# Softmax shift on GpSimd with one exp per group, eight buffers of turned probabilities, unused products ahead of x, and a new order of work

## The chip, the cores and the metric

The kernel runs on one core of a Trainium2 chip. A core has TensorE (matrix products, written to PSUM), VectorE, ScalarE, GpSimd and SyncE (DMA issue), which run side by side and wait for each other through semaphores. The metric is the device time of one execution in microseconds (us), lower is better. In the views PE is TensorE's matmuls, PEld its weight loads, DVE is VectorE, ACT ScalarE, POOL GpSimd and SPq SyncE's queue.

## What is computed

One transformer layer on x of 2048 rows by 128 columns, all in float32: causal attention with 16 heads of 64, whose keys and values come through a latent of 128 columns, then a residual add and a layer norm; then a feed-forward block with FP4 quantisation (blocks of 16) of both operands, width 352, again with residual add and layer norm.

```python
latent_kv = x @ w_kv_down
kv = latent_kv @ w_kv_up            # k and v, 16 heads of 64 each
q = x @ w_q
att = softmax(where(causal, q k^T / 8, -inf))
x = layernorm(x + (att v) @ w_out)
gate, up = fp4_linear(x, w_gate), fp4_linear(x, w_up)     # 352 wide
x = layernorm(x + fp4_linear(silu(gate) * up, w_down))
```

## The kernel before

Heads go in eight pairs `p`; the two heads of a pair use the two row halves of TensorE. The 2048 query rows are 16 tiles of 128, two tiles (`GT`) to a group `g`, so eight groups. A group's scores come in chunks `c` of up to 512 keys (`n_chunks`, L59): groups 0 and 1 have one chunk, 2 and 3 two, 4 and 5 three, 6 and 7 four.

The steps of a group, by the names that the planner uses:

- `S` (TensorE, L1046, and for the mask L1051 and L1054): scores of a tile and chunk, both heads, into two banks of PSUM. `max` (VectorE, L879 or, for the last pair, L876): the negated maximum of the chunk. `exp` (ScalarE, L785): exp of the chunk with that maximum as bias, into `probs`, and the row sum; it frees the bank.
- With more than one chunk, the chunks have different maxima. `F` (VectorE, L886): the lowest negated maximum of each row. `X` (ScalarE, `factors`, L789 to L796): for each of the two tiles and two heads one exp of `lowest - negmax`, so four instructions, into `factor`. `R` (GpSimd, L693): row sums times factors. `N` (VectorE, L896 and L899): total and its reciprocal. `C` (GpSimd, L699): the scale of each chunk. `scale` (GpSimd, L713): each chunk's probabilities times its scale.
- `T` (TensorE, L1071): a unit of two key tiles of probabilities is transposed; `tcopy` (ScalarE L758 or VectorE L867) copies it to one of `UNITS` = 7 buffers `turned`. `M` (TensorE, L1089): the unit times the values, added up in `y_ps`. `T` of a unit waits until `M` of the unit seven before has run. `ycopy` (ScalarE, L838), `O` (TensorE, L1103) and `add` (VectorE, L972) bring the group through the output projection into the residual.
- `P` (TensorE, L1016) and `V` (L1028) project queries, keys and values of the next pair; `pcopy` and `vcopy` copy them out.

Each group has a place in one of four `probs` buffers (`BUFFER`, L56: groups 4 and 6 share one, 5 and 7 another); scores of a group wait until the group before in the same buffer has been transposed whole. The groups run in the order `SEQUENCE` (L43 to L47): a long group of pair p and a short one of pair p + 1 in turn, at the end the long groups of the last pair as `LAST_LONG`. Behind the groups of the last pair the feed-forward blocks follow in `LAST_ORDER`, one for each group: statistics and quantisation on VectorE (L911 to L947), GpSimd's rsqrt (L717 to L723) and last product of a quantisation (L728), two transposes (L1160, L1175), the products `up` (L1167) and `down` (L1184, L1187), silu on ScalarE (L851), which needs another function table than exp.

The order of the instructions on each engine is made at build time by `lay_out` (L332): a list scheduler that takes, of all steps that are ready, the one with the smallest start time by its own durations, plus a leaning from the table `LEAN`, plus `HOLD` where the step needs another tile mode on TensorE or another function table on ScalarE; `TURN` and `STAY` stand for a turn between `S` and `T`. All of a step's PSUM banks come from one ring of seven (`RING`). Each engine then runs its list in order.

At the start SyncE loads x in two halves (L632, L635); GpSimd makes the constants; TensorE waits for these (L1191) and transposes x (`XT`, L1112), then the latent projection (L1016 with `w_d`).

## Time and profile before

| | |
|---|---|
| median of 3 runs | 903.0 us (900.36 to 903.35) |
| the profiled execution | 900.34 us |
| its span, first to last instruction | 898.5 us |
| mean granted clock of TensorE | 0.993 |
| busy: TensorE / ScalarE / VectorE / GpSimd | 856.8 / 675.5 / 671.5 / 449.7 us |
| scores' exps on ScalarE, L785 | 640 instructions, 389.0 us |
| factor exps on ScalarE, L794 | 192 instructions, 42.9 us |
| scaling on GpSimd, L713 | 640 instructions, 392.4 us |

All come from one profiled execution, which took 900.34 us. The time that lies outside the span is 1.84 us. An engine's busy time is the union of its instructions; TensorE's matmuls are pipelined and their ends modelled, so its busy time holds some waiting too. A row of the chain of waits names the engine and line that the end of the program hung on in that stretch; "issue" is time for which no release is seen.

### The profile page before, as it was taken

How to read it: one execution, taken by the hardware profiler on the slowest of the kernel's cores; microseconds unless marked ns; L12 is line 12 of the kernel's file. 1: busy time of each engine (PE TensorE's matmuls, PEld its weight loads, DVE VectorE, ACT ScalarE, POOL GpSimd, SP SyncE). 2: the span in 40 equal slices, each digit the busy share in tenths (PEclk: the TensorE clock that was granted, in tenths of full speed). 3: DMA queues.
4: the chain of work that ended last, by engine and by line, in shares of the span. 5: the costliest groups of instructions: out<-in, count | busy, mean ns of one | idle time of the engine just before them, and what ended most of it. 6: DMA issues, size and time to landing. Idle time of an engine off the chain costs nothing.

```text
span 898.5 us, 25247 instructions
## 1 busy us (share of the span) xinstructions
PE 856.8 (95%) x10025; PEld 552.7 (62%) x10025; DVE 671.5 (75%) x1381; ACT 675.5 (75%) x2005; POOL 449.7 (50%) x816
## 2 busy tenths in 40 slices
PE   7999999999999999999999999999999999988984
PEld 3656567764766557765766566765766566655653
DVE  3887784877769975877668775887667888798875
ACT  3897885879868885888868885879768877888652
POOL 0157646345624297354624655445615771375642
PEclk9999999999999999999999999999999999999997
DMA  3000000000000000000000000000000000000000
GB/s 99 11 1 2 1 2 2 13 3 1 3 13 2 2 2 3 14 2 1 3 12 3 2 2 1 15 1 2 2 4 2 2 2 7 1 7 7 2 20 12
DMA packets 10115, 6.46 MB, mean 7 GB/s; under 512 B 784, under 2 KB 10000, under 8 KB 10000
## 3 DMA queue, kind: packets, MB, share of 16 engines
q1 hardware_dynamic: 10000, 4.85, 1.9%
q8 instruction: 81, 1.33, 0.6%
q14 instruction: 34, 0.28, 0.1%
HBM read 3.75 MB, written 1.05 MB: 5 GB/s over the span
## 4 chain that ended last, share of the span: by engine, by line
PE 84%; ACT 5%; DVE 5%; POOL 3%; issue 2%; DMA 1%; SPq 0%; ACTq 0%; POOLq 0%; DVEq 0%
PE ring L1046 26%; PE y_ps L1089 26%; PE ring L1071 16%; PE ring L1016 7%; ACT probs L785 4%; PE ring L1103 4%; PE ring L1028 3%; POOL probs L713 2%; PE ring L1187 1%; DVE negmax L879 1%; PE ring L1167 1%; DVE negmax L876 1%; DVE turned L867 1%; DMA resid<-in_L_attn_x_dram 1%; ACT ffn L801 1%
## 5 line engine op out<-in xcount | busy, mean ns | idle before, releaser
L785 ACT ACTIVATE probs<-ring,negmax 128x512 f32<-128x512 f32 (+3 forms) x640 | 389.0, 637 | 48.0 <-DVE negmax L879 40.9
L713 POOL TENSOR_SCALAR probs<-probs,scales 128x512 f32<-128x512 f32 (+3 forms) x576 | 359.3, 647 | 2.9
L879 DVE TENSOR_REDUCE negmax<-ring 128x1 f32<-128x512 f32 (+3 forms) x570 | 304.5, 603 | 25.1 <-PE ring L1046 19.2
L867 DVE COPY turned<-ring 128x512 f32<-128x512 f32 (+1 forms) x268 | 162.2, 657 | 103.7 <-PE ring L1071 102.8
L1046 PE MATMUL ring<-k_low,qT 64*128 64x512 f32 (+3 forms) x896 | 211.2, 575 | 6.0 <-ACT probs L785 3.4
L758 ACT COPY turned<-ring 128x512 f32<-128x512 f32 (+1 forms) x308 | 153.4, 574 | 64.3 <-PE ring L1071 63.8
L1089 PE MATMUL y_ps<-turned,v_low 128*64 128x256 f32 (+1 forms) x1664 | 193.0, 375 | 3.8 <-DVE turned L867 2.5
L1071 PE MATMUL ring<-ident,probs 64*128 64x64 f32 x4352 | 161.6, 225 | 5.5 <-issue 5.4
L1071 PEld LDWEIGHTS ring<-ident,probs 64*128 64x128 f32 x4352 | 147.5, 139 | 30.7 <-issue 25.4
L1089 PEld LDWEIGHTS y_ps<-turned,v_low 128*64 128x64 f32 x1664 | 114.3, 137 | 57.1 <-issue 8.4
L785 ACT ACTIVATION_READ_ACCUMULATOR probs<-ring,negmax 128x1 f32 x640 | 141.3, 221 | 0.0
L1046 PEld LDWEIGHTS ring<-k_low,qT 64*128 64x128 f32 x896 | 77.5, 186 | 65.2 <-issue 48.0
L693 POOL TENSOR_TENSOR rowsum<-factor,rowsum 128x8 f32<-128x8 f32 (+2 forms) x48 | 10.3, 214 | 190.2 <-ACT factor L794 190.1
L1046 PE MATMUL ring<-k_high,qT 64*128 64x512 f32 (+3 forms) x384 | 83.5, 509 | 1.4 <-ACT probs L785 0.2
L699 POOL TENSOR_TENSOR scales<-factor,inverse 128x8 f32<-128x8 f32 (+2 forms) x48 | 10.0, 208 | 145.4 <-DVE inverse L899 99.1
L1046 PEld LDWEIGHTS ring<-k_high,qT 64*128 64x128 f32 x384 | 35.3, 185 | 59.7 <-issue 36.6
L1089 PE MATMUL y_ps<-turned,v_high 128*64 128x256 f32 (+1 forms) x640 | 71.6, 361 | 0.0
L1089 PEld LDWEIGHTS y_ps<-turned,v_high 128*64 128x64 f32 x640 | 43.9, 137 | 22.1 <-issue 1.2
L838 ACT COPY yT<-y_ps 128x256 f32<-128x256 f32 x64 | 25.1, 392 | 33.8 <-PE y_ps L1089 33.8
L713 POOL TENSOR_SCALAR probs<-probs,inverse 128x128 f32<-128x128 f32 (+3 forms) x64 | 33.1, 536 | 22.3 <-DVE inverse L893 22.3
L794 ACT ACTIVATE factor<-negmax,lowest 128x2 f32<-128x2 f32 (+2 forms) x192 | 42.9, 335 | 0.0
L1103 PE MATMUL ring<-w_op,yT 128*64 128x128 f32 x512 | 41.3, 282 | 0.6 <-issue 0.5
(109 smaller groups left out, 704.6 us busy)
## 6 DMA issues: line engine op xcount, KB each, us to landing
resid<-in_L_attn_x_dram SPq DMA_DIRECT2D x2, 512.0 KB, 4.8
out_dram<-ffn SPq DMA_DIRECT2D x8, 128.0 KB, 1.8
w_qp<-in_L_attn_w_q_dram SPq DMA_DIRECT2D x8, 64.0 KB, 2.8
w_kp<-in_L_attn_w_kv_up_dram SPq DMA_DIRECT2D x8, 64.0 KB, 3.0
w_vp<-in_L_attn_w_kv_up_dram SPq DMA_DIRECT2D x8, 64.0 KB, 2.2
w_op<-in_L_attn_w_out_dram SPq DMA_DIRECT2D x8, 64.0 KB, 2.3
ffn<-in_L_ffn_w_down_dram SPq DMA_DIRECT2D x1, 176.0 KB, 2.6
ffn<-in_L_ffn_w_gate_dram SPq DMA_DIRECT2D x1, 128.0 KB, 2.6
```

Of the source, the lines that this page charges most:

```text
L713: pool.tensor_scalar(row, row, by, 1.0, ALU.mult, ALU.mult).then_inc(rows_scaled, 1)
L758: return act.copy(to, frm)
L785: act.activation(probs_of(g, t, h, a, m), banks[bank_of(use, h)][:, 0:m], ACT.Exp, bias=negmax[:, g, t, h, c:c + 1], scale=1.0, accum_out= ...
L794: ins = act.activation(factor[:, g, t, h, 0:nc_], negmax[:, g, t, h, 0:nc_], ACT.Exp, bias=lowest[:, g, t, h:h + 1], scale=-1.0)
L867: return dve.tensor_copy(to, frm)
L879: ins = dve.tensor_reduce(negmax[:, g, t, h, c:c + 1], banks[bank_of(use, h)][:, 0:m], AX.X, ALU.max, negate=True)
L1016: ins = pe.matmul(banks[to[k]][cols, :], lhs[:, cols], rhs[:, a:a + BANK], start=True, stop=True)
L1028: ins = pe.matmul(banks[bank_of(it, t // 4)][a:a + HEAD, (t % 4) * P:(t % 4 + 1) * P], latT[:, j * P + a:j * P + a + HEAD], w_vp[p % 2][:, ...
L1046: ins = pe.matmul(into[h][:, 0:m], qT[rows, i * P:(i + 1) * P], keys(p, rows, a, m), start=True, stop=not end)
L1071: ins = pe.transpose(banks[bank_of(it, half)][:, at:at + HEAD], probs_of(g, t, h, j * P, P, rows), ident[rows, rows])
L1089: ins = pe.matmul(y_ps[h * HEAD:(h + 1) * HEAD, lo:GQ], values_of(p, j)[:, 0, h * HEAD:(h + 1) * HEAD], turned_of(p, g, u)[:, a:a + GQ - l ...
L1103: ins = pe.matmul(banks[bank_of(it)][a:a + HEAD, t * P:(t + 1) * P], yT[place % 2][:, t * P + a:t * P + a + HEAD], w_op[p % 2][:, :], star ...
```

## The change

Four things change. `X` becomes one exp per group over all chunks, heads and tiles, without bias; ahead of it a new step `D` on GpSimd subtracts (`lowest` minus `negmax`) into `factor`. `UNITS` goes from 7 to 8. TensorE runs eight products of a cleared tile into `y_ps` before it waits for the constants; VectorE clears that tile first. And the order changes: `LAST_LONG` is 6, 7, 4, 5; `HOLD`, `STAY` and all of `LEAN` have new values, and for the attention steps `LEAN` may have own entries for the first pair ("start"), the last ("end") and a group.

```diff
-UNITS = 7
+UNITS = 8
-SHORT, LONG, LAST_LONG = [0, 1, 2, 3], [4, 5, 6, 7], [5, 4, 7, 6]
+SHORT, LONG, LAST_LONG = [0, 1, 2, 3], [4, 5, 6, 7], [6, 7, 4, 5]
-HOLD = {"PE": 100, "ACT": 0}
-
-TURN, STAY = 55, 0
-
-LEAN = {"ycopy": -300, "S": -300, "turn0": -300, ("pcopy", "DVE"): -200, "e1": -75, "turn1": -300, "P": 75,
...
+HOLD = {"PE": 50, "ACT": -500}
+
+TURN, STAY = 55, 50
+ATTENTION = ("P", "V", "S", "T", "M", "O", "pcopy", "vcopy", "tcopy", "ycopy", "max", "exp", "F", "X", "R", "N", "C",
+             "scale", "add")
+LEAN = {"ycopy": -1000, "S": -300, "turn0": -75, ("pcopy", "DVE"): 100, "e1": 300, "turn1": -150, "P": -150,
...
+        ("start", "vcopy"): 75, ("end", "scale"): -150, ("end", "ycopy"): -300, ("end", "C"): 600,
...
-            steps[("X", p, g)] = Step(("ACT",), 850, [("F", p, g)], 0, mode="exp")
+            steps[("D", p, g)] = Step(("POOL",), 300, [("F", p, g)], 0)
+            steps[("X", p, g)] = Step(("ACT",), 220, [("D", p, g)], 0, mode="exp")
...
-            lean = LEAN.get(it[0], 0)
+            phase = {0: "start", LAST: "end"}.get(it[1]) if it[0] in ATTENTION else None
+            lean = LEAN.get((phase, it[0]), LEAN.get(it[0], 0))
+            if it[0] in ATTENTION:
+                lean += LEAN.get((it[0], it[2]), 0)
...
+        shift = factor
...
+            def shifts(p, g):
+                nc_ = n_chunks(g)
+                pool.wait_ge(lowest_ready, count(("F", p, g)))
+                pool.tensor_tensor(shift[:, g, :, :, 0:nc_],
+                                   lowest[:, g, :, :].unsqueeze(3).to_broadcast([P, GT, 2, nc_]),
+                                   negmax[:, g, :, :, 0:nc_], ALU.subtract).then_inc(shift_ready, 1)
...
             def factors(p, g):
-                act.wait_ge(lowest_ready, count(("F", p, g)))
+                act.wait_ge(shift_ready, count(("D", p, g)))
                 nc_ = n_chunks(g)
-                for t in range(GT):
-                    for h in range(2):
-                        ins = act.activation(factor[:, g, t, h, 0:nc_], negmax[:, g, t, h, 0:nc_], ACT.Exp,
-                                             bias=lowest[:, g, t, h:h + 1], scale=-1.0)
-                ins.then_inc(factor_ready, 1)
+                act.activation(factor[:, g, :, :, 0:nc_], shift[:, g, :, :, 0:nc_],
+                               ACT.Exp).then_inc(factor_ready, 1)
...
+            dve.memset(turned[0][:, 0:P], 0.0).then_inc(zeros_made, 1)
             dve.memset(wgu_n[96:P, 2, :], 0.0).then_inc(rows_cleared, 1)
...
+            pe.wait_ge(zeros_made, 1)
+            for _ in range(8):
+                pe.matmul(y_ps[:, 0:P], turned[0][:, 0:P], turned[0][:, 0:P], start=True, stop=True)
             pe.wait_ge(consts_made, 10)
             body()
```

## Rows read from the trace of the kernel before

**Rows 1.** The page: TensorE's busy time, and the chain by engine.

```profile
PE 856.8 (95%) x10025; PEld 552.7 (62%) x10025; DVE 671.5 (75%) x1381; ACT 675.5 (75%) x2005; POOL 449.7 (50%) x816
PE 84%; ACT 5%; DVE 5%; POOL 3%; issue 2%; DMA 1%; SPq 0%; ACTq 0%; POOLq 0%; DVEq 0%
```

**Rows 2.** Stretches: length, busy PE, PEld, DVE, ACT, POOL, clock, DMA share, GB/s.

```profile
0.00:20.00 20.00, 13.70 (x60) 6.36 (x62) 4.99 (x10) 5.00 (x8) 2.21 (x14) 1.00 0.41 111
...
400.00:500.00 100.00, 98.78 (x1200) 64.09 (x1198) 73.64 (x151) 77.14 (x234) 47.26 (x88) 1.00 0.02 5
...
780.00:840.00 60.00, 54.93 (x600) 35.67 (x598) 48.56 (x99) 45.85 (x126) 41.97 (x71) 0.97 0.02 6
```

**Rows 3.** Waits of the whole run: us in total, times, longest us.

```profile
PEld ring L1046 <- ACT probs L785: 35.7, 42, 1.2
```

**Rows 4.** The chain, 400 to 500 us: shares, then in order: start, us, what.

```profile
by line: PE ring L1046 31.7%; PE y_ps L1089 31.2%; PE ring L1071 18.1%; PE ring L1016 6.9%; PE ring L1103 4.1%; PE ring L1028 3.5%; ACT probs L785 2.1%; issue 1.1%; PE ring L1054 0.7%; DVE negmax L879 0.7%; PE ring L1051 0.2%
...
414.33 0.44 PE ring L1103 x8
...
449.27 0.59 PE ring L1103 x8
449.86 6.04 PE y_ps L1089 x56
...
457.39 0.70 DVE negmax L879
...
458.11 2.12 ACT probs L785 x6
```

**Rows 5.** Timeline of ScalarE around 456 us: start, us, instruction, idle before it.

```profile
456.46 0.48 ACT L758 COPY turned<-ring 128x384 f32<-128x384 f32 x1 [6.07 <-PE ring L1071]
```

**Rows 6.** Timeline of the start, VectorE and TensorE.

```profile
0.81 0.17 DVE L1004 MEMSET ffn<- 32x128 f32 x1 [0.81 <-PEq L1207]
...
4.97 1.94 PE L1112 MATMUL ring<-ident,resid 128*128 128x128 f32 x8 [4.97 <-DMA resid<-in_L_attn_x_dram]
...
8.24 1.97 PE L1112 MATMUL ring<-ident,resid 128*128 128x128 f32 x8 [1.34 <-DMA resid<-in_L_attn_x_dram]
...
10.14 4.47 PE L1016 MATMUL ring<-x_lat,w_d 128*64 128x512 f32 x16
...
11.88 0.14 PEld L1016 LDWEIGHTS ring<-x_lat,w_d 128*64 128x64 f32 x2 [0.59 <-issue]
12.30 0.14 PEld L1016 LDWEIGHTS ring<-x_lat,w_d 128*64 128x64 f32 x2 [0.29 <-issue]
```

**Rows 7.** Timelines of the end: a table load, and L1175 at two places.

```profile
839.33 0.51 ACT L801 ACTIVATE ffn<-ffn,neg_magic 128x256 f32<-128x256 f32 x1 [2.72 <-DVE ffn L923]
839.85 1.28 ACT L851 ACT_TABLE_LOAD   x1
841.15 1.18 ACT L851 ACTIVATE x_lat<-ring 128x352 f32<-128x352 f32 x3
...
882.92 1.51 PE L1175 MATMUL ring<-ident,ffn 128*128 128x128 f32 x6 [3.71 <-POOL ffn L728]
...
889.40 0.85 PE L1175 MATMUL ring<-ident,x_lat 128*128 128x128 f32 x6 [0.49 <-POOL x_lat L728]
```

**Rows 8.** Groups of the page, ScalarE: count, busy us, mean ns, idle before.

```profile
L785 ACT ACTIVATION_READ_ACCUMULATOR probs<-ring,negmax 128x1 f32 x640 | 141.3, 221 | 0.0
...
L794 ACT ACTIVATE factor<-negmax,lowest 128x2 f32<-128x2 f32 (+2 forms) x192 | 42.9, 335 | 0.0
```

**Rows 9.** GpSimd: a group by shape, and its wait for the factor exps.

```profile
L693 POOL TENSOR_TENSOR rowsum<-factor,rowsum 128x16 f32<-128x16 f32 x16 | 3.5, 221 | 61.9 <-ACT factor L794 61.8
...
POOL rowsum L693 <- ACT factor L794: 190.1, 31, 13.1
```

**Rows 10.** The end: the chain at 786 us, and TensorE's timeline at 810 us.

```profile
786.63 6.02 POOL probs L713 x8
...
810.62 1.98 PE L1089 MATMUL y_ps<-turned,v_low 128*64 128x256 f32 x8 [2.51 <-DVE turned L867]
```

More of the change, by code:

```diff
@@ L108 @@
 CHANGE = {"PE": 140, "ACT": 1300}
-HOLD = {"PE": 100, "ACT": 0}
-TURN, STAY = 55, 0
-LEAN = {"ycopy": -300, "S": -300, "turn0": -300, ("pcopy", "DVE"): -200, "e1": -75, "turn1": -300, "P": 75,
[3 rows of a table removed]
-        "tc1": -1000, "V": 150, "pcopy": -600, "max": -300, "down": -1000, "tcopy": -150}
+HOLD = {"PE": 50, "ACT": -500}
[3 more added lines that the diff above has]
+LEAN = {"ycopy": -1000, "S": -300, "turn0": -75, ("pcopy", "DVE"): 100, "e1": 300, "turn1": -150, "P": -150,
+        "silu": 75, "tc0": 150, "sum": -150, "e0": -75, "F": 75, "X": 150, "prod": 300, "ln0a": -150, "q1": -150,
+        "O": -150, "D": -150, "fin0": -600, "fin1": -1000, "exp": -1000, "N": -75, "C": -75, "T": -75,
+        "vcopy": -75, "add": -300, "q0": 75, "tc1": 150, "pcopy": -300, "max": -300, "tcopy": -150,
+        ("start", "vcopy"): 75, ("end", "scale"): -150, ("end", "ycopy"): -300, ("end", "C"): 600,
+        ("start", "pcopy"): -300, ("start", "C"): 75, ("start", "add"): -150, ("end", "vcopy"): -75,
+        ("start", "P"): -300, "R": -1000, ("end", "pcopy"): -150, ("end", "P"): 75, ("end", "T"): -150,
+        ("start", "scale"): -600, ("end", "V"): -1000, ("start", "ycopy"): -150, ("end", "M"): 150, "ln1b": 150,
+        ("start", "V"): 300, ("end", "N"): 150, ("start", "N"): -1000, ("start", "O"): -75, ("start", "S"): -300,
+        ("start", "F"): 600, ("start", "max"): -300, ("start", "R"): -75, ("end", "exp"): -600, "ln1a": -300,
+        ("end", "X"): 75, ("start", "exp"): -1000, ("end", "F"): -300, ("start", "X"): 75, ("end", "tcopy"): 75,
+        ("end", "O"): -150}
 def hidden_free(x):
@@ L518, in block_kernel @@
         consts_made = sem("consts_made")
+        zeros_made = sem("zeros_made")
         tables_cast = sem("tables_cast")
@@ L525, in block_kernel @@
         lowest_ready = sem("lowest_ready")
+        shift_ready = sem("shift_ready")
         factor_ready = sem("factor_ready")
@@ L737, in body @@
                         products(*it[1:])
+                    elif it[0] == "D":
+                        shifts(*it[1:])
                     elif it[0] == "C":
```

3 rows, old and new, of the table LEAN are left out of this document.

## The prediction

> **What bounds the kernel now.** I read the page first. TensorE is busy 95% of the span, ScalarE and VectorE 75% each, GpSimd 50%; but TensorE holds only 84% of the chain that ended last [rows 1]. The two numbers differ because a matmul's end is modelled: TensorE can count as busy while the next weight load waits for a free bank. So the second view is time by stretch [rows 2]: in the repeated middle (400 to 500 us stands for it; eight pairs of heads and the ends share 898.5 us, so a pair takes about 100 us) TensorE is busy 98.8 of 100 us, from 780 to 840 us 54.9 of 60. The third is who waits for whom [rows 3]: weight loads of the scores waited 35.7 us, 42 times, for an exp of ScalarE to free a bank. The fourth is the chain itself [rows 4]. From 449.86 us TensorE multiplies by the values in one run of 56 records, seven units of turned probabilities, 6.04 us; meanwhile ScalarE sits idle 6.07 us [rows 5]; when scores start again at 456 us the chain goes over a maximum (0.70 us) and six entries of exp (2.12 us). The same six-entry piece stands in every period. The kernel is bound by TensorE in the middle, with stalls that come from the order in which runs of work follow each other, and by chains through GpSimd, VectorE and ScalarE after 780 us.
>
> The sum is made against the profiled execution, 900.34 us (898.5 us of span and 1.84 us around it). The median of the runs shown is 903.0 us, 2.66 us more; I add that at the end.
>
> **Unused products ahead of x.** TensorE first works at 4.97 us, when x lands [rows 6]. Until then it waits for the DMA of x. Its eight transposes take 1.94 us, the second eight (from 8.24 us, when the second half of x lands) 1.97 us. At the end of the kernel the same sort of work, six records of L1175, took 1.51 us at one place and 0.85 us at another [rows 7]: the factor of two between the levels of 1.2 and 2.4 GHz. The spacing of weight loads says when it rises: the first projection begins at 10.14 us, its third step at 11.88 us, so 0.87 us for a step, and the fourth comes 0.42 us later, at 12.30 us [rows 6]. The granted clock of this stretch reads 1.00 all the same [rows 2]; here the spacing decides. Eight transposes at the full rate are 8/6 x 0.85 = 1.1 us, so the second eight lose 0.9; the two steps lose 1.74 - 2 x 0.42 = 0.9. The first eight are hidden: TensorE waits 1.34 us behind them for the second half of x. The new products need a cleared tile, a VectorE memset of about 0.17 us at 0.81 us [rows 6], so they run from about 1.1 us. A bank of the projection, 512 columns over both column halves, takes two such steps, 1.7 us at the low rate; a product of 128 columns over the whole array is a quarter, 0.43 us, and eight are 3.4 us, done at some 4.6 us, ahead of x; if later, the 1.34 us hide it. Gain 1.8 us if the clock is up at 8.24 us, nothing if it is not; never below nothing, as the cover stands. I take 1.8. It stays, since TensorE is busy nearly without a break from there.
>
> **One exp and a shift per group.** Today four exps with a pointer bias make the factors of a group: 192 instructions, 42.9 us busy, so 0.89 us per group for 48 groups [rows 8]. The new single exp has 8 to 16 elements and no bias tile. It lies between the shortest instruction of ScalarE on the page, the read of the accumulator with 0.22 us, and the old factor exp of at most four elements with 0.33 us [rows 8]; I take 0.25. ScalarE gets 48 x (0.89 - 0.25) = 31 us back, 3.4% of the span. The Trainium skill (ScalarE: Activation LUTs, What ACT_TABLE_LOAD costs) states 186 ns and 0.833 ns per element without a pointer operand and 93 ns more for a pointer bias; by it the new exp is 0.2 us, 33 us come back instead of 31, and no row of before shows that form.
>
> What of it reaches the end? ScalarE is only 5% of the chain [rows 1]. If its pieces there shrink as its whole work does, 31/675.5 of 45 us is 2 us. Above, it is bounded by the 35.7 us that weight loads waited [rows 3], of which a factor exp stands ahead of a waiting exp in few. Below, the shift is a new step: VectorE's lowest, then GpSimd, then ScalarE. A small tensor_tensor there takes 0.22 us [rows 9], 48 of them 11 us of an engine busy 50%. The product of the row sums waits for the factor exp anyway, 190 us in 31 waits [rows 9], so GpSimd is mostly idle at that point, and the shift falls into that idle time, since the lowest is made before the group's last exps end. I take a gain of 2 us for the exp and a cost of 0.5 us for the detour; together from a gain of 6 to a loss of 10 (the price is worked out with the rivals).
>
> **Eight buffers and the order.** Moving eight units instead of seven lets group 7, with its eight units, be turned whole before its first product. A change from half-row to column tiles costs TensorE 0.15 us: eight records of L1103 take 0.59 us on the chain behind transposes and 0.44 us behind projections [rows 4]. The order that the planner in the code lays out for TensorE has 211 changes between these two, 26 per pair of heads, 4 us per period. HOLD for TensorE falls from 100 to 50, which makes changes cheaper to choose, STAY rises from 0 to 50, which makes fewer turns between scores and transposes, and every entry of LEAN is new, with entries of their own for the first and the last pair. No row shows the new order. What it can win is what is not TensorE's on the chain: in 400 to 500 us ScalarE, VectorE and idle issue hold 2.1, 0.7 and 1.1%, 3.9 us, of which the piece at 457.4 us is the most [rows 4]; over the 6.5 periods of the middle some 25 us. The other bound is a loss: if the order gives each period one more piece like the one at 457.4 us (0.70 + 2.12 us), 18 us. Neither end is near; a fifth of the 25 us, 5 us, is my value, since the stall behind the seven-unit run is a single place that a different run length or an earlier score changes, while the remaining 95% of the period is the same matmuls in any order.
>
> **The end.** The last long groups come as 6, 7, 4, 5 instead of 5, 4, 7, 6. Group 5 uses the probability buffer that group 7 of the pair before has just filled, so the scores of the first of the four must wait until that group is turned; group 6 uses the other buffer, emptied two places earlier. GpSimd's scaling holds the chain here: eight instructions in one piece of 6.02 us at 786.63 us, and TensorE waits 2.51 us at 810.62 us [rows 10]; behind that wait eight records of L1089 take 1.98 us, where the run of 56 has 0.108 us for each, 0.86 us for eight [rows 4]: the clock is at its lower level for a while (0.97 is the mean of 780 to 840 us [rows 2]). Against it: groups 4 and 5 are shorter than 7 and 6, so less attention covers the feed-forward blocks of the later groups. And HOLD for ScalarE falls from 0 to -500: the planner changes between exp and silu sooner. A table load takes 1.28 us, and the next instruction starts 0.02 us behind it [rows 7]; there and back 2.6 us. The same page and section of the Trainium skill states 1.28 us and a drain of 1.38 us, so 2.66 us for one switch; here the instruction ahead of the load ends 0.01 us before it [rows 7], so no drain shows in this trace. By the page each pair of switches would cost 5.3 us instead of 2.6. Bounds: a gain of 9 us (all of the 5.1 us of TensorE's idle time from 780 to 840 us [rows 2] and 4 of the waiting inside its busy time), a loss of 8 us (three more pairs of loads). I take a gain of 2.
>
> **Sum.** 900.34 - 1.8 - 2 + 0.5 - 5 - 2 = 890.0 us profiled, and with 2.66 us for the median 892.7 us, 1.1% less. What is late next: ScalarE's exps behind the maxima, as now, with TensorE at some 99%.
>
> **The rivals.** (a) The order clears most of the repeated stall and the end: 18 of the 25 us and 5 at the end, with the rest as above, about 877 us in the median. For it: the piece is the same in each period, so one better order counts seven times. Against: two thirds of it is a latency (maximum, then exps) that any restart of scores pays. (b) The relief lands where nothing waits and the new order is another of equal worth; only the clock counts: 901 us, within 0.3% (2.7 us, about what a measurement of this kernel can tell from no change). For it: ScalarE waits at 456 us for TensorE and not the reverse, and TensorE is busy 98.8%. (c) Slower: the shift sits in GpSimd's queue behind the scaling of another group, and ScalarE's queue stops at the single exp, with the exps that free banks behind it. Four scalings of a chunk are 3.0 us (half of the eight in 6.02 us [rows 10]); half of that, 1.5 us, for a third of the 48 groups is 24 us of ScalarE's time; with the bank ring of seven covering a good half, 10 us reach the end: 900.34 + 10 - 1.8 + 2.66 = 911 us. It decides once more than some ten groups meet a running scaling; against it stand the 31 waits in which GpSimd is idle. (d) Slower at the end: three extra pairs of table loads (8 us) and the later feed-forward blocks uncovered, against the gains of head and exp: 900.34 + 8 - 1.8 - 1.5 + 2.66 = 908 us. (e) The zero products don't lift the clock by 8.24 us; the forecast holds but for 1.8 us, inside its range.
>
> **How the numbers follow.** Forecast (with e) 0.52, its own range 884 to 899.5; (a) 0.16; (b) 0.14; (c) 0.10; (d) 0.08. Faster by over 0.3% is the forecast and (a), 0.68; within 0.3% 0.14; slower 0.18. The range for eight in ten runs from 880, which takes in the near part of (a), to 905, which takes in (b) and the near part of (d).
>
> **What would show each step.** Head: weight loads of L1016 spaced 0.43 us from the first, and every later piece of the start some 1.8 us earlier. Exp: L794 48 times, 0.2 to 0.3 us each, about 12 us busy, and ScalarE's wait for GpSimd's shift short; if (c) holds, that wait is among the largest of ScalarE. Order: the sum of weight loads' waits for L785 below 35.7 us, the run of 56 gone or ScalarE's idle 6 us beside it smaller, TensorE's share of the chain above 84%. End: the work between 700 us and the last product shorter, no more table loads than before; if (d) holds, more. The prediction is wrong if TensorE's wait for ScalarE grows, or if a period takes 100 us or more.

## The result, and the profile after

The changed kernel takes 907.0 us in the median of ten runs (904.36 to 908.09), the kernel before, run beside it, 903.0 us (900.36 to 903.4): a ratio of 1.0052, with a 95% interval of 1.004 to 1.0063. It is slower by 4 to 5 us where the forecast was 10 us faster, and it lies outside the range. The profiled execution of after took 907.35 us, with a span of 905.6 us; that of before is one of its lowest (900.34), so the two spans differ by 7.1 us, 3.1 us more than the medians. Differences by place below are between these two spans, differences by part go by ratios where both exist.

The page of after: busy time of the engines, the row of granted clock over forty slices, the chain by engine, and the group of the new shift.

```profile
PE 862.2 (95%) x10041; PEld 565.2 (62%) x10041; DVE 677.3 (75%) x1400; ACT 642.7 (71%) x1842; POOL 460.9 (51%) x864
...
PEclk9999999999999999999999999999999999999966
...
PE 85%; DVE 6%; POOL 4%; ACT 3%; issue 2%; DMA 0%; ACTq 0%; POOLq 0%; DVEq 0%
...
L709 POOL TENSOR_TENSOR factor<-lowest,negmax 128x8 f32<-128x8 f32 (+2 forms) x48 | 10.5, 223 | 246.4 <-DVE lowest L910 246.4
```

ScalarE has 33 us less to do (675.5 before [rows 1]), GpSimd 11 us more, as the change intends. In the chain ScalarE's share fell from 5 to 3% and VectorE's and GpSimd's rose by one each. What is new is in the row of the clock: its last two slices are sixes, where before has a single seven:

```profile
PEclk9999999999999999999999999999999999999997
```

The stretches show the same in numbers (start and end, then length, busy PE, PEld, DVE, ACT, POOL, clock, DMA share, GB/s):

```profile
400.00:500.00 100.00, 99.00 (x1214) 64.06 (x1212) 76.36 (x153) 76.24 (x223) 42.18 (x79) 1.00 0.02 5
780.00:840.00 60.00, 50.38 (x553) 33.89 (x550) 45.75 (x96) 39.50 (x103) 31.11 (x51) 0.97 0.03 8
858.00:905.60 47.60, 26.51 (x108) 21.14 (x108) 25.52 (x64) 13.54 (x37) 12.93 (x21) 0.67 0.04 12
```

The middle is a little denser than before (99.00 against 98.78 us [rows 2]), the stretch from 780 to 840 us is thinner (50.38 against 54.93), and the last 47.6 us run at a clock of 0.67. In before the stretch behind the last residual add is shorter and faster:

```profile
867.00:898.50 31.50, 16.84 (x86) 12.63 (x84) 17.94 (x47) 11.42 (x31) 9.12 (x18) 0.85 0.06 17
```

**Where the time went, by markers.** Both kernels add each group's output projection into the residual on VectorE, 64 times. The first such add of the last pair (its group 0) has the same work of TensorE ahead of it in both orders, and the last add of all ends the attention, so these two cut the span into three. First before, then after, from the timeline of VectorE:

```profile
704.21 0.41 DVE L972 TENSOR_TENSOR resid<-ring,resid 128x256 f32<-128x256 f32 x1
...
866.90 0.42 DVE L972 TENSOR_TENSOR resid<-ring,resid 128x256 f32<-128x256 f32 x1 [0.52 <-PE ring L1103]
```

```profile
694.68 0.41 DVE L996 TENSOR_TENSOR resid<-ring,resid 128x256 f32<-128x256 f32 x1
...
857.66 0.42 DVE L996 TENSOR_TENSOR resid<-ring,resid 128x256 f32<-128x256 f32 x1
```

| | before | after | after less before |
|---|---|---|---|
| start to first add of the last pair | 704.2 | 694.7 | -9.5 |
| from there to the last add | 162.7 | 163.0 | +0.3 |
| behind the last add | 31.6 | 47.9 | +16.3 |

So when the last pair begins to land the changed kernel is 9.5 us ahead, a little more than the 8.3 us that the forecast had for head, exp and order together. It is still 9.2 us ahead at the last add, and behind it 16.3 us are given back. Before has the first products (`up`) of two blocks and the second ones (`down`) of three behind its last add; after has those of two and of four. The 108 records of TensorE against 86 are just this: the six transposes and sixteen records of the fifth block's `down`. VectorE is busy for 25.5 us there against 17.9, so what is left behind the last attention is 7.6 us of VectorE more: above all the sixth block's products with silu and its second quantisation, which before has done by then. And TensorE works at the low level. Its timeline in after (start, us, instruction, idle before it):

```profile
861.98 1.49 PE L1212 MATMUL ring<-wd_T,ffn 128*128 128x128 f32 x6
...
866.55 4.52 PE L1192 MATMUL ring<-wgu_T,ffn 128*128 128x352 f32 x8 [0.95 <-ACT ffn L866]
876.19 1.51 PE L1200 MATMUL ring<-ident,x_lat 128*128 128x128 f32 x6 [5.12 <-POOL x_lat L753]
...
880.68 0.83 PE L1212 MATMUL ring<-wd_T,ffn 128*128 128x128 f32 x6
881.35 2.53 PE L1192 MATMUL ring<-wgu_T,ffn 128*128 128x352 f32 x8
...
894.19 1.41 PE L1200 MATMUL ring<-ident,x_lat 128*128 128x128 f32 x6 [3.42 <-POOL x_lat L753]
```

The reader is to compare equal instructions: L1212 takes 1.49 or 0.83 us, L1192 4.52 or 2.53, L1200 1.51 here and 0.85 at the full rate [rows 7]. The slow ones stand behind gaps of up to 5 us in which TensorE waited for GpSimd's last product of a quantisation; the fast ones come after the unbroken work from 876 to 881 us.

**How a block comes late.** The scalings of the long groups hold 34.8% of after's chain between 770 and 836 us. (From 780 to 860 us they hold 17.9% of it, and 21.2% in before, so their share alone doesn't tell the kernels apart.) The chain of after, start, us, what:

```profile
772.78 9.97 POOL probs L738 x12
...
830.62 4.30 POOL probs L738 x4
```

The sixth feed-forward block (that of group 7) then meets the queue of GpSimd. VectorE has its statistics at 832.28 us (first line, VectorE's timeline); GpSimd's list has the twelve scalings of group 5 and a product ahead of the rsqrt; two of the twelve are done by then, and the rsqrt starts at 841.36 us. The first quantisation of the block starts at 846.44 us:

```profile
831.73 0.55 DVE L971 TENSOR_SCALAR veps<-mv 128x2 f32<-128x2 f32 x1
...
846.44 0.41 DVE L935 TENSOR_REDUCE amax<-x_lat 128x16 f32<-128x256 f32 x1
```

```profile
830.62 6.96 POOL L738 TENSOR_SCALAR probs<-probs,scales 128x512 f32<-128x512 f32 x8
837.55 1.38 POOL L753 TENSOR_TENSOR x_lat<-ffn,qscale 128x704 f32<-128x704 f32 x1
838.91 2.48 POOL L738 TENSOR_SCALAR probs<-probs,scales 128x384 f32<-128x384 f32 x4
841.36 0.70 POOL L742 TENSOR_TENSOR rstd<-veps,neg_half 128x2 f32<-128x2 f32 x1
```

GpSimd runs its list in order, so this is laid out at build time: 9 us in which the sixth block stands still, while the `down` of the fifth also falls behind the last attention. No run changed this one place alone, so what the 9 us cost at the end isn't shown.

**The start.** After's timeline of TensorE:

```profile
1.04 3.79 PE L1219 MATMUL y_ps<-turned 128*128 128x128 f32 x16 [1.04 <-DVE turned L1028]
5.17 1.88 PE L1137 MATMUL ring<-ident,resid 128*128 128x128 f32 x8 [0.34 <-DMA resid<-in_L_attn_x_dram]
7.92 1.94 PE L1041 MATMUL ring<-x_lat,w_qp 128*64 128x512 f32 x8 [0.88 <-DVE x_lat L891]
...
11.51 1.09 PE L1137 MATMUL ring<-ident,resid 128*128 128x128 f32 x8
```

The unused products (16 records, since a float32 product is two) end at 4.83 us, ahead of x. The first transposes still take 1.88 us, but the projection at 7.92 us and the second transposes (1.09 us against 1.97 [rows 6]) run at the full rate.

**The shift.** The waits of after, us in total, times, longest: the weight loads of the scores behind an exp, and the product of the row sums behind the factor exp.

```profile
PEld ring L1071 <- ACT probs L812: 18.6, 23, 1.0
```

```profile
POOL rowsum L718 <- ACT factor L819: 39.7, 26, 9.5
```

They were 35.7 us in 42 and 190.1 us in 31 waits [rows 3, 9]. The instructions of the new exp's line (count, shortest/median/longest ns, first and last; below it ScalarE's waits for the shift, us and times):

```profile
L819 ACT ACTIVATE factor<-factor x48: 202/222/318, 39.8 to 818.1; 128x8 f32<-128x8 f32 x16, 128x12 f32<-128x12 f32 x16, 128x16 f32<-128x16 f32 x16
...
  POOL factor L709: 2.3, 4
```

### The profile page after: what moved, and what is told of

The parts are those of the page before. It is cut to its first block, busy times and chain, and to the rows that moved or that the text cites. A ratio compares the mean times of both kernels' runs of the same rounds, so it can differ in the third digit from the quotient of the medians.

```text
span 905.6 us, 25149 instructions
## 1 busy us (share of the span) xinstructions
PE 862.2 (95%) x10041; PEld 565.2 (62%) x10041; DVE 677.3 (75%) x1400; ACT 642.7 (71%) x1842; POOL 460.9 (51%) x864
## 4 chain that ended last, share of the span: by engine, by line
PE 85%; DVE 6%; POOL 4%; ACT 3%; issue 2%; DMA 0%; ACTq 0%; POOLq 0%; DVEq 0%
PE ring L1071 27%; PE y_ps L1114 24%; PE ring L1096 16%; PE ring L1041 7%; PE ring L1128 3%; PE ring L1053 3%; POOL probs L738 3%; DVE negmax L900 2%; ACT probs L812 2%; PE ring L1212 1%; PE ring L1192 1%; DVE turned L891 1%; PE ring L1209 1%; PE ring L1079 1%; DVE ffn L954 1%
## 5 line engine op out<-in xcount | busy, mean ns | idle before, releaser
L891 DVE COPY turned<-ring 128x512 f32<-128x512 f32 (+1 forms) x294 | 176.4, 653 | 72.1 <-PE ring L1096 72.0
L1114 PE MATMUL y_ps<-turned,v_low 128*64 128x256 f32 (+1 forms) x1664 | 197.3, 376 | 0.2 <-ACT turned L785 0.2
L785 ACT COPY turned<-ring 128x512 f32<-128x512 f32 (+1 forms) x282 | 140.8, 575 | 25.6 <-PE ring L1096 25.0
L812 ACT ACTIVATION_READ_ACCUMULATOR probs<-ring,negmax 128x1 f32 x640 | 136.8, 214 | 0.0
L709 POOL TENSOR_TENSOR factor<-lowest,negmax 128x8 f32<-128x8 f32 (+2 forms) x48 | 10.5, 223 | 246.4 <-DVE lowest L910 246.4
L1114 PE MATMUL y_ps<-turned,v_high 128*64 128x256 f32 (+1 forms) x640 | 68.6, 358 | 0.0
L1114 PEld LDWEIGHTS y_ps<-turned,v_high 128*64 128x64 f32 x640 | 46.0, 137 | 23.0 <-issue 0.9
L1128 PEld LDWEIGHTS ring<-w_op,yT 128*64 128x64 f32 x512 | 28.0, 136 | 20.2 <-issue 10.2
L900 DVE TENSOR_REDUCE negmax<-ring 128x2 f32<-128x1024 f32 (+3 forms) x36 | 37.3, 1077 | 2.6 <-PE ring L1071 1.7
```

The source lines that it names most:

```text
L785: return act.copy(to, frm)
L812: act.activation(probs_of(g, t, h, a, m), banks[bank_of(use, h)][:, 0:m], ACT.Exp, bias=negmax[:, g, t, h, c:c + 1], scale=1.0, accum_out= ...
L891: return dve.tensor_copy(to, frm)
L900: ins = dve.tensor_reduce(negmax[:, g, t, :, c], ring[:, b:b + 2, 0:m], AX.X, ALU.max, negate=True)
L1114: ins = pe.matmul(y_ps[h * HEAD:(h + 1) * HEAD, lo:GQ], values_of(p, j)[:, 0, h * HEAD:(h + 1) * HEAD], turned_of(p, g, u)[:, a:a + GQ - l ...
L1128: ins = pe.matmul(banks[bank_of(it)][a:a + HEAD, t * P:(t + 1) * P], yT[place % 2][:, t * P + a:t * P + a + HEAD], w_op[p % 2][:, :], star ...
```

## The experiments

Two theories of the end stand against each other. **Theory 1: clock and layout.** The new order leaves more feed-forward work behind the last attention, where it is a chain through four engines; the gaps in that chain also drop TensorE's clock. **Theory 2: the chain alone.** The slow matmuls lie where something else is late anyway, or the sequence of groups (6, 7, 4, 5) is the cause. Other runs take the parts at the start and on ScalarE one by one.

**Products in the gaps of the end.** After, with 48 unused products of the identity in the gaps behind its last output projection, from 858 us on. The table names the step that they stand ahead of, blocks counted from 0.

```diff
+UNUSED = {('turn1', 4, 0): 6, ('down', 4): 2, ('up', 6, 0): 2, ('turn1', 5, 0): 16, ('down', 5): 1, ('turn1', 6, 0): 5, ('down', 6): 2, ('turn1', 7, 0): 12, ('down', 7): 2}
...
                 for it in ORDERS["PE"]:
+                    for _ in range(UNUSED.get(it, 0)):
+                        pe.matmul(y_ps[:, 0:P], ident[:, :], ident[:, :], start=True, stop=True)
```

> The changed kernel, and 49 unused products of the identity (128x128, into y_ps) on TensorE among its last steps: 6, 16, 3+2 and 12 of them ahead of the transposes and products of the last four feed-forward blocks, where TensorE idled 1.9, 5.1, 1.1 and 3.4 us. The order is otherwise unchanged, the output too. Theory 1 (the end lost half of its time to TensorE's lower clock level: down, up and turn1 of the last blocks took 1.49, 4.5 and 1.5 us where they took 0.83, 2.6 and 0.85 elsewhere, 8 to 9 us on the chain): the records of these lines are back at 0.83, 2.6 and 0.85 us, the time from the last add (858.1 us) to the end of the span falls from 47.5 to 39 to 41 us, the median from 907.0 to 899 to 901. Theory 2 (the end is long only because one block more of VectorE's work stands behind the last attention; the clock costs nothing there): the records shorten but the median stays at 906 to 907.

Measured: 900.8 us, ratio 0.9975 (0.9961 to 0.9988), 7.0 us less than after by the ratios. The stretch behind the last add:

```profile
859.00:899.60 40.60, 28.75 (x200) 25.30 (x198) 25.28 (x63) 13.31 (x37) 12.84 (x21) 0.95 0.05 14
```

Clock 0.95 instead of 0.67, and 40.6 us instead of 47.6, with VectorE's work the same (25.3 us). Of the 16.3 us that the end gives back, 7 are the clock. (The medians differ by 6.2 us; this profile comes to its last add 1.6 us later, counted from the first add of the last pair, with the same instructions up to there.) Its timeline shows how: 32 records, 16 products, fill the gap ahead of a turn, and what follows is at the full rate.

```profile
868.17 3.73 PE L1157 MATMUL y_ps<-ident 128*128 128x128 f32 x32
873.49 0.85 PE L1203 MATMUL ring<-ident,x_lat 128*128 128x128 f32 x6 [1.59 <-POOL x_lat L754]
```

What remains is 9 us more than before's 31.5, of which VectorE alone is busy for 7.3.

**Other sequences of the last long groups.**

```diff
-SHORT, LONG, LAST_LONG = [0, 1, 2, 3], [4, 5, 6, 7], [6, 7, 4, 5]
+SHORT, LONG, LAST_LONG = [0, 1, 2, 3], [4, 5, 6, 7], [6, 7, 5, 4]
```

> The changed kernel with LAST_LONG = 6, 7, 5, 4 instead of 6, 7, 4, 5, a single edit; the planner's order of the end follows from it, and has only two whole feed-forward blocks behind the last output projection, as the kernel before, where the changed kernel has three and part of a fourth. Theory 1 (the loss is at the end and comes from which work the planner leaves behind the last attention): the last add is some 6 us later, the stretch behind it 31 to 36 us instead of 47.5, the median 896 to 902. Theory 2 (the loss is not of the order of the end): 906 to 909.

Measured: 905.4 us, 1.0035 (1.0022 to 1.0047); the span is 904.1 us, the last add 8 us later than in after (865.70), 38.4 us from it to the end, and the clock in most of that lower still:

```profile
870.00:898.00 28.00, 16.86 (x59) 12.67 (x60) 14.02 (x29) 7.59 (x19) 4.43 (x6) 0.62 0.02 5
```

The expected 896 to 902 us missed, and so did the 31 to 36 us behind the last add. VectorE has 17.1 us to do there and TensorE 64 records, no more than before has, so here it isn't a further block that makes the end long; and nearly all of the lead is gone already at the last add. The next run goes back to before's sequence, with all else new:

```diff
-SHORT, LONG, LAST_LONG = [0, 1, 2, 3], [4, 5, 6, 7], [6, 7, 4, 5]
+SHORT, LONG, LAST_LONG = [0, 1, 2, 3], [4, 5, 6, 7], [5, 4, 7, 6]
```

> The changed kernel with LAST_LONG = 5, 4, 7, 6 as in the kernel before, a single edit. The planner then changes the function table of ScalarE seven times in place of five. Theory 1 (the new LAST_LONG, with what the planner makes of it, is what lost 16 us at the end): from the last add to the end 31 to 35 us, the median 898 to 903. Theory 2 (the new LEAN values do the harm at the end, whatever the sequence): more than 40 us from the last add to the end, and 905 us or more.

Measured: 907.0 us, 1.0049 (1.0035 to 1.0062), as slow as after. The last add, and the stretch behind it:

```profile
864.54 0.42 DVE L996 TENSOR_TENSOR resid<-ring,resid 128x256 f32<-128x256 f32 x1
```

```profile
864.90:905.20 40.30, 19.91 (x80) 15.17 (x80) 18.11 (x49) 11.69 (x30) 9.27 (x19) 0.72 0.05 14
```

So the sequence isn't the cause: with the old sequence and the new leanings the loss is whole, only divided otherwise, 40.7 us behind a last add that comes 6.9 us later than in after. There are two table loads more here. What was left to explain the loss were `LEAN`, `HOLD` and `STAY`.

**Filling the gaps of 6, 7, 5, 4.** The sequence 6, 7, 5, 4 with 54 products.

```diff
+UNUSED = {('turn0', 6): 14, ('up', 6, 0): 2, ('turn0', 7): 3, ('up', 7, 0): 2, ('turn1', 6, 0): 18, ('down', 6): 2, ('turn1', 7, 0): 11, ('down', 7): 2}
```

> The kernel of e2 (LAST_LONG 6, 7, 5, 4) with 54 unused products of the identity behind its last output projection, in the gaps of 3.9, 0.6, 5.1, 0.7, 3.4 and 0.7 us that TensorE has there; the order is that of e2. In e2 the stretch behind the last add was 38.0 us with the clock's mean at 0.62 from 870 us, where the kernel before has the same list of TensorE work and 31.2 us. Theory 1 (what is lost there against the kernel before is the clock: up 4.46 for 2.60 us, turn1 twice 1.51 for 0.85, down twice 3.8 for 1.9 on the chain): 6 to 7 us less than e2, median 898.5 to 899.5, the best of all, and the stretch behind the last add 31 to 32 us. Theory 2 (the wait for VectorE's and GpSimd's quantisation hides the faster products): 902 or more.

Measured: 900.0 us, 0.9971 (0.9958 to 0.9984), 5.8 us less than without them, and 32.6 us from the last add to the end instead of 38.4. The clock's price shows a second time, in another order.

**The same in the kernel before.** 24 products in its gaps.

```diff
+UNUSED = {('turn1', 6, 0): 14, ('down', 6): 2, ('turn1', 7, 0): 3, ('down', 7): 2, ('turn0', 7): 3}
```

> The kernel before with 24 unused products of the identity behind its last output projection: 14 in its gap of 3.7 us, the rest in short ones. Its clock is low only from 882.9 to 888.9 us, of which the chain holds the turn1 of 1.51 us. Theory 1: 0.5 to 1.5 us less, 901.3 to 902.5. Theory 2 (such products win as much in every version): 5 us or more.

Measured: 902.4 us, 1.0001 (0.999 to 1.0012), span 898.5 as before:

```profile
867.20:898.50 31.30, 19.51 (x132) 16.03 (x130) 18.16 (x47) 11.24 (x31) 8.95 (x17) 0.95 0.06 17
```

The clock is up from 0.85 to 0.95, but from the last add to the end it takes 31.7 us as without the products (31.6). The interval leaves room for the half microsecond that was expected at least, not for more than 0.9 us. So the few slow matmuls of before's end are not what its end waits for: the clock costs only where the slowed work is the last to be ready. Theory 2 is right for before and wrong for after.

**The old leanings for the end.** After, but the planner takes before's `LEAN`, its `HOLD` (100 and 0) and `STAY` 0 for the attention steps of the last pair (not for the shift) and for all steps of the feed-forward blocks and weights. The first 810 of TensorE's 1062 steps stay as in after.

```diff
+def old_end(it):
+    return (it[0] in ATTENTION and it[1] >= 7) or it[0] not in ATTENTION + ("D",)
...
+            old = old_end(it)
+            if old:
+                lean = OLD_LEAN.get(it[0], 0)
...
-                    lean += STAY
+                    lean += 0 if old else STAY
...
-                key = (start + lean + LEAN.get((it[0], e), 0) + (HOLD[e] if changes else 0), st.rank, start)
+                key = (start + lean + (OLD_LEAN if old else LEAN).get((it[0], e), 0) + (((100 if e == 'PE' else 0) if old else HOLD[e]) if changes else 0), st.rank, start)
```

> The changed kernel with all it has (shift, one exp, eight buffers, products ahead of x, LAST_LONG 6, 7, 4, 5), but the planner leans by the table LEAN, HOLD and STAY of the kernel before for the attention steps of the last pair and for all feed-forward and weight steps. Behind the last output projection TensorE then has two whole blocks left, not three. The first seven pairs are laid out as in the changed kernel. Theory 1 (the loss of 16 us is in the layout that the new leaning values give the last pair and the feed-forward blocks, by GpSimd and VectorE in order there and by the lower clock that follows): first add of the last pair at 736 to 738 us as in the changed kernel, the last add near 858 to 862, 33 to 38 us behind it, median 894 to 900. Theory 2 (sequence 6, 7, 4, 5 itself loses it, whatever the leaning): 904 or more.

Measured: 892.0 us (891.78 to 893.17), 0.9896 (0.9879 to 0.9912), with before at 901.1 us beside it: faster than both kernels. The last add, and the stretch behind it:

```profile
856.92 0.42 DVE L1006 TENSOR_TENSOR resid<-ring,resid 128x256 f32<-128x256 f32 x1 [0.44 <-PE ring L1138]
```

```profile
857.30:890.00 32.70, 17.97 (x84) 13.19 (x82) 18.20 (x48) 11.89 (x32) 8.85 (x16) 0.80 0.05 16
```

The last add is within a microsecond of where after has it; 32.7 us follow instead of 47.6, with 18.2 us of VectorE as in before. So the leanings of the last pair and of the blocks, taken together, cost after 14 to 15 us (by ratios and by medians), and the sequence 6, 7, 4, 5 is harmless under the old ones. GpSimd's list is another too. The rsqrt of the sixth block now comes ahead of the twelve scalings of group 5, 17 us earlier than in after, and waits for VectorE only:

```profile
824.10 0.70 POOL L752 TENSOR_TENSOR rstd<-veps,neg_half 128x2 f32<-128x2 f32 x1 [1.17 <-DVE veps L981]
...
826.25 5.97 POOL L748 TENSOR_SCALAR probs<-probs,scales 128x512 f32<-128x512 f32 x8
```

**Products on top of it, and a fourth sequence.** First 39 products in its gaps, then the same with `LAST_LONG` 4, 7, 5, 6.

```diff
+UNUSED = {('turn0', 6): 4, ('up', 6, 0): 2, ('turn0', 7): 3, ('up', 7, 0): 2, ('turn1', 6, 0): 15, ('down', 6): 2, ('turn1', 7, 0): 9, ('down', 7): 2}
```

> The kernel of e9 with 39 unused products of the identity in TensorE's gaps behind the last output projection, in the order of e9. Theory 1 (the clock falls in every version that leaves long gaps there): 2 to 6 us less than e9, the records of down at 0.83 us, the best version, 891 to 896. Theory 2 (e9 keeps the clock as the kernel before does): within 1 us of e9.

```diff
-SHORT, LONG, LAST_LONG = [0, 1, 2, 3], [4, 5, 6, 7], [6, 7, 4, 5]
+SHORT, LONG, LAST_LONG = [0, 1, 2, 3], [4, 5, 6, 7], [4, 7, 5, 6]
```

> As e10, with LAST_LONG 4, 7, 5, 6. By theory 1 the sequence matters less than the leaning: within 4 us of e10. If the sequence is what counts (the last group is 6, as in the kernel before, with more attention to cover the feed-forward blocks), it is 4 us or more ahead of e10.

Measured: 892.0 us, 0.9889 (0.987 to 0.9908), and 891.7 us, 0.9887 (0.9868 to 0.9905). Neither differs from the run without products by more than the intervals, and the 2 to 6 us expected of the products did not come. Behind the last add:

```profile
858.70:891.10 32.40, 22.69 (x162) 19.46 (x160) 18.68 (x48) 11.63 (x32) 8.87 (x16) 0.96 0.06 17
```

The clock is up from 0.80 to 0.96, and from the last add to the end it takes 32.8 us instead of 33.1. In this layout too the lower clock of the end costs nothing that shows.

**The old leanings for the blocks alone.**

```diff
 def old_end(it):
-    return (it[0] in ATTENTION and it[1] >= 7) or it[0] not in ATTENTION + ("D",)
+    return (it[0] in ATTENTION and it[1] >= 8) or it[0] not in ATTENTION + ("D",)
```

> As e9 (old leaning values at the end), but only for the feed-forward and weight steps; the attention steps of the last pair lean as in the changed kernel. Behind the last output projection TensorE has three blocks less one transposition left, as in the changed kernel, but the order among them differs. Theory 1 (what counts is how much of the feed-forward work the whole layout leaves behind the last attention, not which of the two tables leans): slower than e9 by 10 us or more, 902 to 912, with the clock's mean below 0.8 behind the last add. Theory 2 (the new feed-forward leaning alone did the harm): within 4 us of e9's 892.0.

Measured: 913.5 us, 1.0131 (1.0113 to 1.0149), the slowest of all and 1.5 us above what was expected. Its last add is at 866.56 us, and behind it:

```profile
866.00:911.60 45.60, 18.51 (x76) 15.38 (x76) 21.23 (x50) 10.63 (x27) 10.56 (x16) 0.67 0.03 9
```

With attention that leans the new way and blocks that lean the old way both losses come together: a last add as late as in before and, behind it, 45.0 us, nearly as long as in after. The old leanings for the blocks don't help by themselves; the attention of the last pair has to be laid out for them. The reverse, old leanings for that attention alone, was not run, and which entries of `LEAN`, or whether `HOLD` for TensorE and `STAY`, make the difference stays open.

**The ends side by side.** From the same two markers, in us; "both" is the time from the first add of the last pair to the end:

| leanings of the end | `LAST_LONG` | first add of the last pair | to the last add | behind it | both |
|---|---|---|---|---|---|
| before (all old) | 5, 4, 7, 6 | 704.2 | 162.7 | 31.6 | 194.3 |
| after (all new) | 6, 7, 4, 5 | 694.7 | 163.0 | 47.9 | 210.9 |
| the same, products | 6, 7, 4, 5 | 694.0 | 164.6 | 41.0 | 205.6 |
| new | 6, 7, 5, 4 | 693.8 | 171.9 | 38.4 | 210.3 |
| the same, products | 6, 7, 5, 4 | 694.1 | 172.3 | 32.6 | 204.9 |
| new | 5, 4, 7, 6 | 693.9 | 170.7 | 40.7 | 211.4 |
| old | 6, 7, 4, 5 | 694.5 | 162.4 | 33.1 | 195.5 |
| old, products | 4, 7, 5, 6 | 694.6 | 162.7 | 32.4 | 195.1 |
| new attention, old blocks | 6, 7, 4, 5 | 693.8 | 172.8 | 45.0 | 217.8 |

With the new leanings the last stage takes 210 to 211 us in three sequences, with the old ones 194 to 196 in three. Only after loses all of it behind the last add; the other layouts with new leanings for the attention lose 8 to 10 us ahead of it.

**Without the products at the start.**

```diff
-            dve.memset(turned[0][:, 0:P], 0.0).then_inc(zeros_made, 1)
...
-            pe.wait_ge(zeros_made, 1)
-            for _ in range(8):
-                pe.matmul(y_ps[:, 0:P], turned[0][:, 0:P], turned[0][:, 0:P], start=True, stop=True)
```

> The changed kernel without the eight products ahead of x and the memset for them; the same order. By the prediction: 1.8 us slower, 908.8 us, with the first projections at half rate (weight loads 0.85 us apart, then 0.43 us). Theory 2 (the clock is low at 7.9 us either way or the first stretch is bound by x's second half): 907.0, no change.

Measured: 908.0 us, 1.0055 (1.0035 to 1.0075). By the ratio that can't be told from after; by the markers it can: the first add of the last pair is at 696.87 us, 2.2 later than in after, and the span is 1.7 us longer. (The profiles that share after's start and middle have this add between 693.8 and 694.7 us, so 2.2 may be up to 3.1.) The weight loads of its first projection stand 0.85 us apart:

```profile
8.77 0.26 PEld L1040 LDWEIGHTS ring<-x_lat,w_qp 128*64 128x64 f32 x2 [0.58 <-issue]
...
9.62 0.26 PEld L1040 LDWEIGHTS ring<-x_lat,w_qp 128*64 128x64 f32 x2 [0.59 <-issue]
```

In after the same loads stand at 8.37 and 8.80 us, 0.43 apart.

**The products alone, in the kernel before.** The same lines put into before.

```diff
+            dve.memset(turned[0][:, 0:P], 0.0).then_inc(zeros_made, 1)
...
+            pe.wait_ge(zeros_made, 1)
+            for _ in range(8):
+                pe.matmul(y_ps[:, 0:P], turned[0][:, 0:P], turned[0][:, 0:P], start=True, stop=True)
```

> The kernel before with the eight unused products of a cleared tile ahead of x, nothing else. By the prediction: the second transposes take 1.1 us and the projections run at full rate from the first, 1.8 us less, 901.1 us. Theory 2 (the gain seen between the changed kernel and e4 belongs to the new order of the start alone): 902.5 or more.

Measured: 899.9 us, 0.9978 (0.9964 to 0.9991), so 2.0 us less, and the first add of the last pair is at 702.57 us instead of 704.21, 1.6 us earlier. Its second transposes run at the full rate:

```profile
8.50 1.09 PE L1114 MATMUL ring<-ident,resid 128*128 128x128 f32 x8 [1.38 <-DMA resid<-in_L_attn_x_dram]
```

**Four exps without the shift, in after's order.**

```diff
                     elif it[0] == "D":
-                        shifts(*it[1:])
+                        continue
...
-                act.wait_ge(shift_ready, count(("D", p, g)))
+                act.wait_ge(lowest_ready, count(("F", p, g)))
...
-                act.activation(factor[:, g, :, :, 0:nc_], shift[:, g, :, :, 0:nc_],
-                               ACT.Exp).then_inc(factor_ready, 1)
+                for t in range(GT):
+                    for h in range(2):
+                        ins = act.activation(factor[:, g, t, h, 0:nc_], negmax[:, g, t, h, 0:nc_], ACT.Exp,
+                                             bias=lowest[:, g, t, h:h + 1], scale=-1.0)
+                ins.then_inc(factor_ready, 1)
```

> The changed kernel in its own order, but without the shift on GpSimd, and with the four factor exps with bias of the kernel before. ScalarE's busy time rises by some 31 us. By the prediction (2 us of it reach the end, 0.5 us for the detour come off): 1 to 2 us slower, 908 to 909, the last add 1 to 3 us later than 858.1. Theory 2 (ScalarE's relief lands where it waits for TensorE anyway): within 0.5 us of 907.0. Theory 3 (the order was laid out for the short exp, so the long one stalls it): 3 us slower or more.

Measured: 910.1 us, 1.0074 (1.0058 to 1.0089), 2.0 us more than after by the ratios; the spans differ by 2.7 us, the medians by 3.1, so theory 3's 3 us isn't quite ruled out. Busy times of its page:

```profile
PE 864.6 (95%) x10041; PEld 566.4 (62%) x10041; DVE 679.0 (75%) x1400; ACT 671.9 (74%) x1986; POOL 452.0 (50%) x816
```

ScalarE's busy time is 29.2 us up for 2 to 3 us of the end: a tenth to a fifteenth of the work taken off ScalarE reached the time. The first add of the last pair came 1.0 us later than in after, the last add 2.7.

## Why the prediction was wrong

**The end is the step that failed.** It was taken as a gain of 2 us between a gain of 9 and a loss of 8. Measured between the first add of the last pair and the end are 16.6 us more, 0.3 ahead of the last add and 16.3 behind it. Three things in that step were at fault. "Less attention covers the feed-forward blocks of the later groups" named what happened but had no price: one more block whose second half lies behind the last add is 7.6 us of VectorE's work in a chain. Its cause was wrong too: it blamed the shorter last groups, and under the old leanings the same sequence does no harm. The lower clock behind gaps had a row (1.98 against 0.86 us [rows 10]) and was read as a detail of one place; where each block waits for GpSimd it is 7 us (by the ratios; 6.2 us between the medians of 907.0 and 900.8). And the loss was bounded by table loads, which did not come: six of them in both kernels, and the planner lays out the same order with `HOLD` for ScalarE at 0 as at -500. Rival (d) had the right sign and place, but its time (908) is near by luck: it priced the end at 8 us by table loads where it cost 16.6, and counted 3.3 us of gains ahead of it where there were 9.5. The bound should have been made from what the end holds. Behind the last add of before stand three second halves of blocks and two first ones, 31.6 us; one more half is a fifth of that, some 6 us, and every matmul there can take twice as long. It would still have missed the 8 to 9 us that two other sequences lose ahead of the last add.

**Head: right.** 1.8 us forecast; 2.0 us by the ratio in before (0.8 to 3.2) and 1.6 at the marker, 2.2 at the marker in after. The clock is up by the first projection, as the spacing shows.

**Exp and shift: right in size.** 2 less 0.5 forecast, 2.0 measured by the ratios, up to 3 by spans and medians. The exp takes 0.222 us in the median where 0.25 was taken. The Trainium skill (ScalarE: Activation LUTs, What ACT_TABLE_LOAD costs) has 186 ns and 0.833 ns per element without a pointer operand, from which 0.20 us for twelve elements is an estimate; the shortest here is 0.202 us, and the median lies about a tenth above the estimate. Rival (c), a ScalarE stopped behind the shift, fell: 2.3 us in four waits. The shift has 246 us of GpSimd's idle time ahead of it, and 223 ns in a free queue is no cost that shows.

**Order and buffers: right in sign and near in size.** 5 us forecast. At the first add of the last pair after is 9.5 us ahead; the head is 2.2 and the exp 1.0 of that, which leaves 6.3 for the new order and the eighth buffer together. They were not separated. Some 2 us of it are there when the first pair ends (the add of its group 4 is at 90.89 us in before and at 86.56 in after, 4.3 ahead with the head), which the forecast did not have; over the six periods from there to the same add of the seventh pair (693.60 and 683.92 us) after wins another 5.3 us, 0.9 a period, with the exp in it. The stall that the forecast aimed at is seen in the chain of after:

```profile
449.71 5.98 PE y_ps L1114 x56
455.69 1.75 PE ring L1053 x32
457.44 0.44 PE ring L1128 x8
457.87 1.75 PE ring L1053 x32
459.62 2.03 PE ring L1096 x60
461.65 0.80 PE ring L1071 x4
```

The run of 56 is still there, but projections of the next pair and a run of transposes now follow it, and the scores find their banks free: the piece of 0.70 and 2.12 us [rows 4] is gone. Those projections are work that had to be done anyway; it is moved to where it covers a latency.

**The sum.** The forecast without its last term is 900.34 - 1.8 - 1.5 - 5 + 2.66 = 894.7 us. The kernel with after's start, exp and middle and before's leanings at the end took 892.0, beside a before at 901.1 instead of 903.0; by its ratio that is 893.6. So three of the four terms stand in size, and the fourth, a gain of 2 us, was a loss of 14 us by the ratio (4.7 us in all, with 9.5 won ahead of it) and of 16.6 between the two spans. The chance of 0.18 for slower was too small for a change of every entry of `LEAN`, whose effect on the end no row of before could show.

## What to carry to other kernels

In a kernel whose last stage is a chain through several engines, measure from the last piece of the dense work to the end, and price what a new order leaves behind that point, block by block. A gain in the dense part is safe only when the tail is held fixed; here 9 us were won and 16 given back. Look ahead of that point too: two other sequences lost half of it before the last add. Fill gaps of TensorE with unused products only where its slowed work is the last to be ready: that was worth 6 to 7 us in two orders and nothing in two others.

## What the runs showed of the hardware

At the end of after TensorE ran at its low level behind waits such as the one of 5.12 us ahead of 876.19, and at the full one again from 880.68; with unused products in the waits the granted clock of that stretch was 0.95 instead of 0.67. The Trainium skill (TensorE: Matmul & The Clock Gate, Part 1) has the two levels, 1.2 and 2.4 GHz, and the fall when the array idles; the trace agrees, with 1.49 against 0.83 us for the same six records. Products ahead of the first DMA raised it for the projection at 7.92 us, though the first transposes, straight behind them, still took 1.88 us; the granted clock of the page reads 1.00 there all along, so at the start the spacing of the loads has to be read. A rsqrt of 0.70 us on GpSimd waited 9 us behind ten scalings of another group and a product, which stood ahead of it in the list.
